# Order of two VectorE instructions in a step of a pipelined differential attention: row maximum ahead of the greater-of

### What does this kernel compute?

```python
def attn(x, Wq, Wk1, Wk2, Wv, Wo, lambda_logit):        # 16 heads of 8, T = 512, causal
    q, k1, k2, v = (split_heads(x @ W.T) for W in (Wq, Wk1, Wk2, Wv))
    s1 = where(causal, einsum('bhqd,bhkd->bhqk', q, k1) * SCALE, MIN_VAL)
    s2 = where(causal, einsum('bhqd,bhkd->bhqk', q, k2) * SCALE, MIN_VAL)
    a = softmax(s1) - sigmoid(lambda_logit)[None, :, None, None] * softmax(s2)
    a = a / maximum(sum(abs(a), -1, keepdims=True), 1e-06)
    return einsum('bhqk,bhkd->bhqd', a, v).transpose(0, 2, 1, 3).reshape(B, T, 128) @ Wo.T

x = x + 0.5 * ffn(layernorm(x))
x = x + attn(layernorm(x))
x = x + 0.5 * ffn(layernorm(x))
```

### Which lines change?

In VectorE's step, the row maximum of the step is issued ahead of the greater-of units of the same step instead of behind them. The instructions, their operands and waits, and all other engines' orders are the same.

```diff
@@ step_dve(v, g)
                 n = quad_at(g, COEF)
                 if n is not None:
                     coef_dve(v, n)
+                if g < NQ * SLOTS:
+                    max_dve(v, g)
                 for k in range(len(UNITS)):
                     n = quad_at(g, U_AT[k])
                     if n is not None:
                         greater_dve(v, n, k)
-                if g < NQ * SLOTS:
-                    max_dve(v, g)
                 n = finished_at(g)
                 if n is not None:
                     finish_dve(v, n)
```

### Where does the old version spend its time?

One profiled execution on the slowest core, in us unless ns is written; L12 is line 12 of the kernel. 1 busy time (PEld: TensorE's weight loads), 2 busy tenths in 40 slices (PEclk: granted clock), 3 DMA queues, 4 the chain that ended last, 5 costly groups with the idle time before them and its releaser, 6 DMA issues.

```text
span 723.8 us, 13932 instructions
## 1 busy us (share of the span) xinstructions
PE 541.6 (75%) x4434; PEld 266.6 (37%) x4434; DVE 416.6 (58%) x855; ACT 367.1 (51%) x661; POOL 356.8 (49%) x587
## 2 busy tenths in 40 slices
PE   4367797756898798798798788988788775317982
PEld 3266687511332222333232222322222231116872
DVE  6542143483578877677868477788577345342222
ACT  1033354204676684775657557757568763104540
POOL 6732332212546556555637654654655758321441
PEclk9999898756999898899889869999779885558997
DMA  7955547331210011310011301101100003115654
GB/s 135 268 136 154 146 140 218 115 110 50 96 55 24 16 38 49 121 38 9 30 37 48 120 23 34 38 5 35 52 3 4 5 2 99 64 44 147 179 161 136
DMA packets 51640, 57.61 MB, mean 80 GB/s; under 512 B 8665, under 2 KB 35809, under 8 KB 51537
## 3 DMA queue, kind: packets, MB, share of 16 engines
q1 hardware_dynamic: 48464, 50.34, 24.5%
q0 software_dynamic: 2720, 5.59, 2.3%
q10 hardware_dynamic: 384, 0.79, 0.5%
HBM read 38.68 MB, written 20.16 MB: 81 GB/s over the span
## 4 chain that ended last, share of the span: by engine, by line
PE 42%; DVE 17%; SPq 10%; POOL 9%; ACT 8%; issue 6%; DMA 6%; DVEq 0%; ACTq 0%; POOLq 0%
DVE NM L1196 7%; PE sums L953 7%; PE pair L661 6%; PE pair L649 5%; PE sums L966 5%; DVE arena L1223 5%; PE pair L906 4%; PE pair L890 3%; PE pair L922 3%; ACT arena L1070 3%; POOL arena L1331 2%; SPq L1463 2%; SPq L267 2%; PE pair L936 2%; PE single L979 1%
## 5 line engine op out<-in xcount | busy, mean ns | idle before, releaser
L1196 DVE TENSOR_REDUCE NM<-pair 128x2 f32<-128x1024 f32 (+3 forms) x176 | 196.5, 1124 | 113.4 <-PE pair L906 113.2
L1070 ACT ACTIVATE arena<-pair 128x1024 f32<-128x1024 f32 (+1 forms) x160 | 150.5, 944 | 58.1 <-PE pair L922 56.5
L1331 POOL TENSOR_SCALAR_AFFINE_SELECT arena<-arena 128x512 f32<-128x512 f32 x128 | 91.1, 718 | 125.8 <-ACT arena L1070 99.8
L1223 DVE TENSOR_TENSOR arena<-arena 128x1024 f32<-128x1024 f32 (+1 forms) x96 | 105.9, 1107 | 19.6 <-POOL arena L1346 19.6
L953 PE MATMUL sums<-arena,VE 128*32 128x128 f32 (+3 forms) x1024 | 100.7, 479 | 13.8 <-POOL arena L1331 9.9
L695 POOL DMA_INDIRECT rows_by_token<-arena,home x53 | 51.1, 964 | 104.4 <-DVE arena L690 102.3
L1079 ACT ACTIVATE arena<-pair 128x1024 f32<-128x1024 f32 (+1 forms) x96 | 85.1, 893 | 31.0 <-PE pair L936 27.1
L673 ACT ACTIVATE arena<-pair,B1T 128x128 f32<-128x128 f32 x212 | 60.6, 368 | 75.1 <-PE pair L649 70.1
L890 PE MATMUL pair<-maskb,identb 128*128 128x128 bf16 (+2 forms) x352 | 62.5, 263 | 35.3 <-DVE NM L1196 31.2
L1346 POOL TENSOR_SCALAR_AFFINE_SELECT arena<-arena 128x256 f32<-128x256 f32 (+1 forms) x96 | 61.6, 643 | 52.2 <-ACT arena L1079 51.9
L922 PE MATMUL pair<-stack 54*128 54x128 bf16 (+3 forms) x512 | 69.0, 320 | 17.1 <-DMA stack<-maxima 9.2
(11 more groups left out here) (190 smaller groups left out, 589.6 us busy)
## 6 DMA issues: line engine op xcount, KB each, us to landing
arena<-in_L_ffn_w_dram SPq DMA_DIRECT2D x53, 256.0 KB, 2.7
stack<-stacks SPq DMA_DIRECT2D x96, 96.0 KB
stacks<-parts SPq DMA_DIRECT2D x11, 384.0 KB, 2.6
arena<-rows_by_expert SPq DMA_DIRECT2D x53, 64.5 KB
stacks<-parts SPq DMA_DIRECT2D x11, 256.0 KB, 3.2
arena<-rows_by_token SPq DMA_DIRECT2D x8, 256.0 KB, 3.5
stacks<-parts SPq DMA_DIRECT2D x11, 128.0 KB, 2.7
X<-in_L_attn_x_dram SPq DMA_DIRECT2D x4, 256.0 KB, 3.9
```

What stands on the lines that cost most here:

```text
L1070: a_.activation(of_pars(st, h, len(items)), o[:, :, 0:len(items) * W], ACT.Exp).then_inc(pair_a, 1)
L1196: v.tensor_reduce(NM[:, n % 2].rearrange("p (b g i) -> p b g i", b=2, i=BPB)[:, :, at:at + m, w - 1], pair[:, AT_PAIR["s", g] % 3, :, 0:m ...
L1223: v.tensor_tensor(e1, e1, e2c, ALU.max).then_inc(u_d, 1)
L1331: return pool.affine_select(out=e, in_=e, compare_op=ALU.is_ge, fill=0.0, base=0, pattern=[[0, 4], [1, P]], channel_multiplier=-1)
```

### How long did it take before?

| what | value |
|---|---|
| median of 3 runs | 725.48 us (724.59 to 730.64) |
| profiled execution | 725.63 us, span 723.8 us |
| TensorE busy (matmul) | 541.6 us, 75% |
| VectorE busy | 416.6 us, 58% |
| ScalarE busy | 367.1 us, 51% |
| GpSimd busy | 356.8 us, 49% |
| row maximum L1196 | 176 times, 196.5 us, mean 1124 ns |
| greater-of L1223 | 96 times, 105.9 us, mean 1107 ns |
| chain that ended last | PE 42%, DVE 17% (L1196 7%, L1223 5%) |

### Did it help?

The kernel now needs 2.7% more time.

The changed kernel took 747.26 us in the median (741.11 to 752.09), the kernel before beside it 726.78 us: a ratio of 1.0271, interval 1.0182 to 1.0361. The profiled execution took 747.94 us, with a span of 746.1 us (22.3 us more than before). Busy time of VectorE went from 416.6 to 422.0 us, of TensorE from 541.6 to 553.3 us, of GpSimd from 356.8 to 345.9 us; the mean granted clock of TensorE in the two profiles is 0.858 and 0.846. Executions over 1.5% slower than the fastest of their kernel, all at lower granted clocks, are left out of every ratio: one of 13 of the kernel before, four of ten with units 0, 1 and 2 put back, one of ten of the control.

The account below looks back on a forecast made before the run. TensorE's in-order list was taken to bound the attention, VectorE around slots 9 to 2. Losses up to 0.9 us a quad, at most 11 us over 13 quads, netted to about 5.5 us, gave 731 us, range 722 to 741.

Parts of the forecast that it names:

- The likeliest case: Whole kernel: a time within 1% of the kernel before, chance 0.50.
- slower by over 1%: Whole kernel: the change costs more than 1% in time, chance 0.40.
- slot 9's idle stretch would be left empty: VectorE, slot 9: idles before the maximum, where its greater-of unit ran from 444.18 to 445.40; the unit follows the maximum.
- slot 10's maximum would start as before: VectorE, slots 9 to 10: still one maximum, the coefficients and one unit between, so the start stays at 448.34.
- slot 0's maximum would lose 0.27 us: VectorE, slot 0: a 1.22 us unit stands ahead instead of 0.95 us; 0.27 us later, and TensorE waits on it.
- the sum in slot 3 would wait about 0.6 us: TensorE, slot 3: slot 2's unit ends at 431.49, its sum was wanted at 430.88; about 0.6 us of new wait.
- not every quad pays both: Only some quads bear both the slot 0 and slot 3 losses, together up to 0.9 us in a quad.
- maxima in slot 9 whose scores were already there gain up to 1.2 us: VectorE, slot 9: where scores were there when the unit started, the maximum comes up to 1.2 us sooner.
- this netting: Per quad: losses up to 0.9 us, less gains, taken as 0.4 to 0.5 us net, about 5.5 us.
- The way to a gain: Units waited 19.6 us for GpSimd ahead of ready maxima; if half held TensorE's banks, about 716 us; over 1% faster: 0.10.

Follow-up runs that it names:

- the control: The kernel before, VectorE's order untouched, with TensorE's sums in slots 3 and 4 each one step later; ratio 1.0038 (1.0001 to 1.0076).

### Why was the prediction wrong?

The forecast was 731 us, with 722 to 741 us as its range; it came out at 747.26 against 726.78 us. The direction was right, and so was the mechanism in the main: a greater-of unit that used idle time loses it, and TensorE waits for it. The size was not: 5.5 us were forecast, from 0.4 to 0.5 us a quad, and 20.5 us measured. The likeliest case, a change within 1%, did not come; slower by over 1% had been given 0.40.

**The cause.** A slot is one of the eleven steps of a quad of four heads, and a unit one of a quad's six greater-of instructions. VectorE has idle stretches ahead of the scores of slots 2 and 9, and a stretch with little or no gap behind them. The greater-of units of those slots used to run in the idle stretches. Issued behind the maximum, a unit leaves its idle stretch empty and is added to the busy one. VectorE's idle time in front of maxima rose by 19.7 us (113.2 to 132.9), while the span rose by 22.3 us with nearly the same VectorE work. The largest single piece is the unit in slot 2, 0.95 us long: moved alone behind its maximum it made the kernel 1.36% slower, and put back alone in the changed kernel it left 1.31% of 2.71%. TensorE's waits for VectorE, for maxima and greater-of units together, split alike: 12.3 us more with the whole change, 8.4 us with that unit alone moved, 3.6 us with it alone put back. TensorE meets the lateness first at the sum that needs the unit (1.14 us of wait at full clock), but asking for it later does not help: with that sum one step later the ratio was still 1.0211 and a wait stood at the next sum (0.85 us); with that one later too it was 1.0284, with a wait at the last sum (0.80 us). The waits for greater-of units in the whole span fell from 12.8 to 10.7 and 7.7 us without a gain in time, and what held TensorE instead is open.

**Step by step.**

- That slot 9's idle stretch would be left empty: right. Idle time of 1.15 us stands where the unit ran in the quad read, and some stands there in eleven of thirteen quads.
- That slot 10's maximum would start as before: wrong, a term put at nothing. In the quad read it came 0.42 us later after slot 9's (3.35 against 2.93 us), and 4.2 us later in thirteen quads together. The sum counted the right instructions, but with slot 9's unit in front of them the coefficients (a few short instructions of slot 10) moved into the time of a GpSimd instruction, and the last of them took 0.65 us instead of 0.17; in eight of the thirteen quads it took 0.44 us or more. With the units of slots 9, 10 and 0 back in front it took 0.17 us in all quads.
- That slot 0's maximum would lose 0.27 us, as a unit of 1.22 us stands ahead of it instead of one of 0.95: right in the quad read (2.27 us from slot 10's maximum to slot 0's, against 2.00), and 0.21 us on average of the twelve quads that have one.
- That the sum in slot 3 would wait about 0.6 us for the unit moved in slot 2: the right wait, and near the mean by luck. The 0.6 us came from a quad in which TensorE ran in part at its lower clock (0.76 on average). There its sum comes 1.57 us after the start of slot 2's maximum; at full clock it comes after 0.94 us (311.38 to 312.32), while the unit ends as late as ever. Measured in the twelve quads concerned: 1.0 to 1.14 us in six, 0.51 us in two at the lower clock, 0.33 us in one and nothing in three, where the sum came late anyway: 8.0 us together, 0.66 us a quad.
- That not every quad pays both, and that maxima in slot 9 whose scores were already there gain up to 1.2 us, so that 11 us at most shrink to 5.5: this netting failed most. That not every quad pays is so: of three quads with equal clocks two grew by 1.81 and 1.80 us and one became 0.54 us shorter. But the gains were small. Slot 9's maximum came 1.3 us sooner after slot 8's in two of the thirteen quads and 0.3 to 0.4 us in two more, and TensorE's waits for maxima ahead of the transposed scores, which fell, gave back 2.2 us. Against them stand 7.9 us more of waits for greater-of units and 6.6 us more for other maxima: 12.3 us net where 5.5 were forecast.
- The way to a gain, maxima no longer stuck behind units that wait for GpSimd (given 716 us): it did not come. The units still waited 17.9 us for GpSimd (19.6 before).

**The clock.** TensorE's mean granted clock was 0.848 over the changed kernel's executions and 0.855 over those of the kernel before. Executions at the same clock of 0.852 took 741.11 and 746.58 us changed, 728.08 and 728.53 us before, so 12.6 to 18.5 us of the difference are there without it, and the forecast had no term for the rest. An estimate for the parts: 25 executions of the kernel before, with mean clocks of 0.838 to 0.866, lie within 3.5 us of a line that rises by 3.6 us for each 0.01 of clock lost. The changed kernel lies 17 us above that line, the kernel with slot 2's unit alone moved 9 us, the one with it alone put back 7 us. Whether the lower mean clock of the rest follows from TensorE's new waits was not settled.

### What carries over to other kernels?

An instruction that can run early is worth most in the idle time ahead of the one that waits; letting the critical instruction go first empties that time and adds the work to the busy stretch behind it. When a wait is found at one consumer, ask whether the producer has any idle time after it: if not, moving that consumer need not win time, as it did not here, twice. And a price read from one quad does not hold for all: the same wait for VectorE was 0.51 us where TensorE ran at its lower clock, up to 1.14 us at full clock, since TensorE arrives earlier there, and nothing where its work came late anyway.

### What did the runs show of the hardware?

In these traces a VectorE instruction with two SBUF operands and a GpSimd instruction hold each other up. The last coefficient instruction (128x16, both operands in SBUF) took 0.17 us in every quad of the kernel before, and 0.65 us where a GpSimd cut (the instruction that clears the exponentials beyond the diagonal) of 0.63 us had started 0.01 us ahead of it. GpSimd shows the same from the other side: in the kernel before a 128x512 cut that started 0.46 us after a greater-of instruction of 1.22 us took 1.25 us, another 0.63 us. With the change its busy time fell by 10.9 us (356.8 to 345.9) though it did the same work, the 128x512 cut taking 663 ns on average instead of 718.

The Trainium skill, "SBUF — State Buffer", section "Who interferes with whom", says that a VectorE instruction with two SBUF inputs contends with a GpSimd instruction that reads SBUF, that the port pair they share is an exclusive lock, and that the order of issue decides which of the two blocks. The trace agrees: the 0.65 us end as the 0.63 us of the GpSimd instruction do, within 0.03 us. So the order of two VectorE instructions changed a third one's length, which is the 0.42 us that the forecast missed in the quad read.
